# Gate groups and tensor products for the neighbours in the last body, and value weights by row tiles in the first

## The chip, the cores and the metric

One core of a Trainium2 chip runs the whole program. The metric is the device time of one execution in microseconds (us). Three executions of the kernel before took 1025.87, 1026.33 and 1027.24 us; the median is 1026.33.

## What is computed

The input x has 8 batches of 512 rows and 512 columns, in fp32. Each batch goes through a conditioning product with one of 32 weight matrices, an RWKV-like attention with 16 heads and chunks of 128 positions, a reaction-diffusion operator, and a mixture of 8 experts with capacity 512. Cut to what the change touches:

```python
h = einsum('bct,bcd->bdt', x, weights[subjects])
xx = shift(h) - h
r, k, v, g = (h + xx * maa_r) @ Wr.T, (h + xx * maa_k) @ Wk.T, (h + xx * maa_v) @ Wv.T, gelu((h + xx * maa_g) @ Wg.T)
y = chunked_linear_attention(r, k, v, decay, bonus)
x = x + (group_norm(y) * ln_w + ln_b) * g @ Wo.T
lap_x = (yp_x[:, :, :-2] - 2.0 * y + yp_x[:, :, 2:])
lap_y = (yp_y[:, :-2, :] - 2.0 * y + yp_y[:, 2:, :])
du_dt = zX * lap_x + zY * lap_y + zR * y * (1.0 - y)
logits = du_dt @ Wr + br
x = x + moe(du_dt, softmax(logits), W1, b1, W2, b2)
```

In the operator y is the x of the line above; its edges are reflected.

## The kernel before, in words

Five instruction streams are written by hand and meet only at semaphores: SP starts DMAs, TensorE multiplies, ScalarE (act) copies, rounds and computes functions, VectorE (dve) does the elementwise work, GpSimd (pool) does a decay product and the scatter DMAs. Every large product is split: both operands are rounded to a high part by ScalarE, VectorE subtracts it for the low part, and TensorE adds three products (L488 to L490, `split_product`), each of 128 by 512 columns. Products of plain fp32 operands are used where operands are not split. PSUM has eight banks, LOW[0..3] and HIGH[0..3].

The order is one of bodies, b = 0 to 9. Body b does the projections and the attention of batch b, the output product and residual of batch b-1, and the Laplacian and router of batch b-2. The projections go V, K, R, then the output product of b-1, then G. Each is made for four row tiles tt (contraction) and four column groups m, tt outside; the mixed operand of tile t = 4p + tt is made by `h_scaled` (L940), `mixed_tile` (L1271), `mix_high` (L951) and `mixed_low` (L1279) in turn, with a ring of four slots. Then come four chunks c: scores, transposes of k, product with the masked scores, one quarter of the next batch's conditioning product, variance, state products. In the last body (b = 7) there is no next batch, and `keep_at_work` (L713) fills that place with products of a tile of ones whose result nobody reads.

The first body. SP loads x and the conditioning weights of batch 0, then five weight matrices (`load_p`, L404), V first. VectorE centres V's weights over each head (L1628 to L1634). ScalarE rounds them (`p_high`, L964, after the tables of exponentials L919 to L926), then K's, and only then reads the conditioning product out of the banks (`h_evac`, L928). VectorE's `p_low` (L1285) does both low parts before the first mixed tile. R's weights are rounded after mix_hi 5, G's after V's banks are read out, Wo's at the end of the body. SP waits for R's low part before it loads the next batch; R's raw weights lie where that batch's x goes. After the last mixed tile VectorE finishes the decay tables (`tables`, L1251), wo_lo and the operands of the next conditioning product (`cond_low`, L1475) before the first mask (L1441). GpSimd waits for all tables and then stores zeros into the slots, 10 MB in ten DMAs.

The last body (b = 7). Batch 6's Laplacian is computed by VectorE in the four chunks, a row tile r at a time (`laplacian`, L1292 to L1323): a sum of the two column neighbours, their edge, the product lq * y (lq is made by ScalarE, `lap_factor`, L1009), and three multiply-adds for columns, upper row and lower row: six operations. In each chunk VectorE does the masks and kdec, `state_step` (L1453), `normalize` of the chunk before (L1488), in chunk 0 also the second half of batch 5's router (`router`, L1359), and the Laplacian at the end. Batch 5's transposes and router products lie between the G products (`between_g`). Normalisation 2 and deviation 2 are done in body 8, by VectorE after the last Laplacian.

Body 8. TensorE does the last variance, the transposes of batch 6's du (`du_transpose`, L545), its router products (`logits`, L593), and then the output product of batch 7, which waits for the low part of z. Then follow batch 7's Laplacian, router and scatter, and the experts, which wait for the scatter.

## Time and profile before

| | |
|---|---|
| median of three executions | 1026.33 us |
| the profiled execution's own time | 1026.46 us |
| its span | 1024.7 us |
| mean granted TensorE clock | 0.985 |
| TensorE busy | 988.1 us, 96% |
| VectorE busy | 730.0 us, 71% |
| ScalarE busy | 518.4 us, 51% |
| GpSimd busy | 132.3 us, 13% |

The span runs from the first to the last instruction of the profiled execution; the time of an execution holds 1.8 us more. Busy shares are means over stages with different limits, so the stretches around the change are read on their own. A matmul record's duration overlaps that of the next one; the pitch between starts says what one costs. An fp32 product shows as two records.

### The profile page before, as it was taken

The numbers are of one execution on the slowest core, as the hardware profiler recorded it, in microseconds if no ns is written. First come the engines' busy times: TensorE is split into PE (matmuls) and PEld (weight loads), VectorE is DVE, ScalarE is ACT, GpSimd is POOL, SyncE is SP. The second block draws the span as 40 slices with busy tenths as digits, with TensorE's granted clock in tenths as the row PEclk, the third lists the DMA queues.
The fourth block names the chain that finished last, engine by engine and source line by source line (L and its number), as shares of the span: only waits on it lengthen the run. The fifth ranks groups of instructions, "written<-read, shape, count | busy, mean of one in ns | idle before, by whom it ended". The sixth has DMA issues, their size and how long they took to land.

```text
span 1024.7 us, 18980 instructions
## 1 busy us (share of the span) xinstructions
PE 988.1 (96%) x7568; PEld 776.4 (76%) x7568; DVE 730.0 (71%) x1461; ACT 518.4 (51%) x843; POOL 132.3 (13%) x102
## 2 busy tenths in 40 slices
PE   8898999999999999999999999999989899999996
PEld 5685786688778868877886788688867778888884
DVE  3677853795879588778958895887699456474742
ACT  4774743573476338346734763483345244444421
POOL 0210010000300020011003000200201103241532
PEclk9899999999999999999999999999998899999998
DMA  9831004002300510130033005101603264858554
GB/s 304 347 130 64 2 1 144 2 1 95 133 2 1 171 58 1 57 140 34 1 103 126 2 1 184 45 0 42 247 24 144 84 225 92 257 101 249 124 91 53
DMA packets 38982, 99.38 MB, mean 97 GB/s; under 512 B 5890, under 2 KB 6146, under 8 KB 34802
## 3 DMA queue, kind: packets, MB, share of 16 engines
q1 hardware_dynamic: 29026, 70.37, 20.3%
q0 software_dynamic: 8864, 27.40, 10.2%
q8 instruction: 58, 0.95, 0.4%
q10 hardware_dynamic: 1008, 0.45, 0.2%
q14 instruction: 26, 0.21, 0.1%
HBM read 58.23 MB, written 35.78 MB: 92 GB/s over the span
## 4 chain that ended last, share of the span: by engine, by line
PE 78%; DVE 10%; DMA 6%; issue 2%; ACT 1%; SPq 1%; POOL 0%; POOLq 0%; DVEq 0%; ACTq 0%
PE bank L488 20%; PE bank L490 19%; PE bank L489 19%; PE bank L502 4%; DMA w_raw<-in_w 3%; PE bank L696 3%; PE bank L603 3%; PE bank L704 2%; PE bank L637 2%; PE bank L682 2%; DVE att L1444 2%; DMA b_sb<-in_b 2%; PE bank L561 1%; DMA att<-in_wproj 1%; PE bank L831 1%
## 5 line engine op out<-in xcount | busy, mean ns | idle before, releaser
L488 PE MATMUL bank<-mix_hi,p_hi 128*128 128x512 f32 x384 | 153.0, 399 | 0.0
L490 PE MATMUL bank<-mix_hi,p_lo 128*128 128x512 f32 x384 | 149.7, 390 | 0.0
L489 PE MATMUL bank<-mix_lo,p_hi 128*128 128x512 f32 x384 | 149.6, 390 | 0.0
L1715 POOL TENSOR_TENSOR rdec<-kr,rpow 128x512 f32<-128x512 f32 x24 | 31.5, 1325 | 592.5 <-PE bank L603 451.2
L1444 DVE TENSOR_TENSOR att<-bank,decay 128x512 f32<-128x512 f32 x128 | 81.3, 681 | 4.3 <-PE bank L696 4.3
L490 PEld LDWEIGHTS bank<-mix_hi,p_lo 128*128 128x128 f32 x384 | 72.1, 188 | 15.1
L488 PEld LDWEIGHTS bank<-mix_hi,p_hi 128*128 128x128 f32 x384 | 72.2, 188 | 13.4
L489 PEld LDWEIGHTS bank<-mix_lo,p_hi 128*128 128x128 f32 x384 | 72.3, 188 | 13.3
L962 ACT ACTIVATE mix_hi<-mixed_even 128x512 fp32r<-128x512 f32 x64 | 40.3, 630 | 79.5 <-DVE mixed_even L1276 54.1
L1763 POOL DMA_INDIRECT out_rows<-res,tok_i x32 | 60.6, 1892 | 143.8 <-DVE res L1677 136.4
L1276 DVE SCALAR_TENSOR_TENSOR mixed_even<-hs,maa_sb,mixed_even 128x512 f32<-128x512 f32 x64 | 47.9, 748 | 18.7 <-ACT mixed_even L948 18.3
L488 PE MATMUL bank<-p_hi,mix_hi 128*128 128x512 f32 x128 | 54.7, 427 | 5.4 <-DVE mix_lo L1282 5.4
L1282 DVE TENSOR_TENSOR mix_lo<-mixed_odd,mix_hi 128x512 fp32r<-128x512 f32 x64 | 45.6, 713 | 19.0 <-ACT mix_hi L962 19.0
L1472 DVE TENSOR_TENSOR w_lo<-w_raw,w_hi 128x2048 fp32r<-128x2048 f32 x16 | 36.6, 2290 | 29.0 <-ACT w_hi L938 22.6
L1181 ACT ACTIVATE sq<-bank 128x512 f32<-128x512 f32 x32 | 19.0, 594 | 72.2 <-PE bank L696 72.2
L1497 DVE SCALAR_TENSOR_TENSOR zt<-yc,lnwb,zt 128x128 f32<-128x128 f32 x128 | 55.3, 495 | 0.0
L1050 ACT ACTIVATE rdec<-bank 128x512 f32<-128x512 f32 x24 | 14.4, 599 | 79.5 <-PE bank L561 79.5
L502 PE MATMUL bank<-xw 128*128 128x512 f32 x112 | 53.4, 597 | 0.0
L948 ACT ACTIVATE mixed_even<-hs,maa_not 128x512 f32<-128x512 f32 x64 | 46.2, 721 | 12.4 <-DVE mix_lo L1282 12.1
L1668 DVE TENSOR_TENSOR ht_lo<-ht,ht_hi 128x512 fp32r<-128x512 f32 x32 | 22.2, 695 | 41.6 <-ACT ht_hi L1214 41.6
L488 PE MATMUL bank<-wo_hi,z_hi 128*128 128x512 f32 x128 | 51.1, 399 | 0.4 <-issue 0.4
L488 PE MATMUL bank<-xt_hi,w_hi 128*128 128x512 f32 x128 | 50.6, 396 | 0.5 <-DVE xt_lo L1662 0.5
(201 smaller groups left out, 2361.7 us busy)
## 6 DMA issues: line engine op xcount, KB each, us to landing
w_raw<-in_w SPq DMA_DIRECT2D x16, 1024.0 KB, 13.7
slots<-du POOLq DMA_DIRECT2D x8, 1032.0 KB
rows_sb<-slots SPq DMA_DIRECT2D x8, 1032.0 KB, 7.8
xw<-in_x SPq DMA_DIRECT2D x32, 256.0 KB, 3.1
xw<-in_wcond SPq DMA_DIRECT2D x32, 256.0 KB, 3.6
x1h<-in_x SPq DMA_DIRECT2D x8, 1024.0 KB, 4.8
out_rows<-x1h SPq DMA_DIRECT2D x8, 1024.0 KB
x1h<-x1h SPq DMA_DIRECT2D x16, 224.0 KB
```

Of the source, the lines that this page charges most:

```text
L488: pe.matmul(dst, lhs_hi, rhs_hi, start=start, stop=False)
L489: pe.matmul(dst, lhs_hi, rhs_lo, start=False, stop=False)
L490: return pe.matmul(dst, lhs_lo, rhs_hi, start=False, stop=stop)
L502: last = pe.matmul(dst[:], xw[:, 0, r, ms], xw[:, 1, r, :], start=False, stop=r == KT - 1)
L948: act.activation(mixed[t % 2][:], hs[:, tt, 1:T + 1], ACT.Copy, scale=maa_not[:, p, tt:tt + 1]).then_inc(s_scaled, 1)
L962: act.activation(mix_hi[:, t % RING, :], mixed[t % 2][:], ACT.Copy).then_inc(s_mhi, 1)
L1276: dve.scalar_tensor_tensor(m, hs[:, tt, 0:T], maa_sb[:, p, tt:tt + 1], m, ALU.mult, ALU.add).then_inc(s_mixed, 1)
L1282: dve.tensor_tensor(mix_lo[:, t % RING, :], mixed[t % 2][:], mix_hi[:, t % RING, :].bitcast(F32), ALU.subtract).then_inc(s_mix, 1)
L1444: dve.tensor_tensor(att[:, i, :], HIGH[i][:], decay[:, i, :, :].rearrange("p h q -> p (h q)"), ALU.mult).then_inc(s_mask, 1)
L1472: dve.tensor_tensor(w_lo[:, e, w, :, :], w_raw[:, e, w, :, :], w_hi[:, e, w, :, :].bitcast(F32), ALU.subtract).then_inc(s_wlo, 1)
L1497: dve.scalar_tensor_tensor(z_chunk(zt, c)[:, g], yc[:, c % 2, g * P:(g + 1) * P].rearrange("p (q r) -> p r q", r=KT), lnwb[:, 1, g:g + 1], ...
L1763: pool.indirect_dma_start(out, bass.IndirectOffsetOnAxis(tok_i[:, e, r:r + 1], 0), res[:, e, r, :], None, compute_op=ALU.add).then_inc(s_a ...
```

## The change

First body: V's weights are loaded, centred, rounded and split by row tiles (four DMAs, `centre`, `v_low`), each tile of V's product waits for its own low part, and the first four mixed tiles are made right behind that, one after the other. K's rounding comes after them on both engines, with the tables other than the decay ones behind it (`tables_rest`). R's and G's rounding come later in the body. `s_plo` thus no longer counts V.

Last body: G's product is made by column groups. Groups 0 and 1 stand around batch 5's transposes and router products, groups 2 and 3 in chunk 0 in place of the dummies; three of them use bank LOW[3] in turn. `neighbours` computes, in each chunk, the up, down, left and right terms of batch 6's Laplacian as products with diagonal tiles holding zX and zY, into LOW[3]; VectorE is left with lq * y and one sum. Deviation 2 and normalisation 2 move ahead of the last squares and the last Laplacian, the first w_lo moves into body 8. The core of the diff, where the changes of semaphore counts that follow from it are left out:

```diff
@@ SP @@
             load_xw(Step(0, 0))
-            load_p(PV_)
+            for kk in range(KT):
+                sp.dma_start(p_raw[PV_][:, kk, :], wproj[PV_].rearrange("(k p) o -> p k o", p=P)[:, kk, :]
+                             ).then_inc(s_wv_in[kk], 16)
@@ TensorE @@
             def project(b, p, banks, free, between=None):
-                pe.wait_ge(s_plo, p + 1)
+                if p != PV_:
+                    pe.wait_ge(s_plo, p)
                 for tt in range(KT):
+                    if p == PV_:
+                        pe.wait_ge(s_vlo, tt + 1)
...
+            def gate_group(b, m):
+                dst = (LOW[3], LOW[3], LOW[3], LOW[0])[m]
+                if m == 0:
+                    pe.wait_ge(s_pev, b.at(16, 4 * PG_))
+                elif m < KT - 1:
+                    pe.wait_ge(s_pev, b.at(16, 4 * PG_ + m))
+                ms = slice(m * P, (m + 1) * P)
+                for tt in range(KT):
+                    pe.wait_ge(s_mix, b.at(16, 4 * PG_ + tt + 1))
+                    ins = split_product(dst[:], p_hi[:, PG_, tt, ms], p_lo[:, PG_, tt, ms], mix_hi[:, tt, :],
+                                        mix_lo[:, tt, :], tt == 0, tt == KT - 1)
+                ins.then_inc(s_proj, 1)
...
+            def neighbours(b, n):
+                r = LAP_ORDER[n]
+                dst, y = LOW[3], x1h[:, r + 1, :]
+                if n == 0:
+                    pe.wait_ge(s_diag, 2)
+                    pe.wait_ge(s_x1, b.at(4, 4))
+                    pe.wait_ge(s_halo, b.at(96, 96))
+                    pe.wait_ge(s_pev, (b + 1).at(16, 16))
+                else:
+                    pe.wait_ge(s_lap, b.at(20, 5 * n))
+                pe.matmul(dst[:], diag[:, 1, :], x1h[:, r, :], start=True, stop=False, skip_group_check=True)
+                pe.matmul(dst[:], diag[:, 1, :], x1h[:, r + 2, :], start=False, stop=False, skip_group_check=True)
+                pe.matmul(dst[:, 1:D], diag[:, 0, :], y[:, 0:D - 1], start=False, stop=False, skip_group_check=True)
+                pe.matmul(dst[:, 0:D - 1], diag[:, 0, :], y[:, 1:D], start=False, stop=False, skip_group_check=True)
+                pe.matmul(dst[:, 0:D:D - 1], diag[:, 0, :], y[:, 1:D - 1:D - 3], start=False, stop=True,
+                          skip_group_check=True).then_inc(s_near, 1)
...
-                if b.exists():
+                if b.exists() and not is_last(b):
                     project(b, PG_, LOW, free_g, between_g)
+                elif b.exists():
+                    gate_group(b, 0)
+                    du_transpose(b - 2, 0)
+                    du_transpose(b - 2, 1)
+                    logits(b - 2, 0)
+                    du_transpose(b - 2, 2)
+                    logits(b - 2, 1)
+                    du_transpose(b - 2, 3)
+                    gate_group(b, 1)
+                    logits(b - 2, 2)
+                    logits(b - 2, 3)
...
-                    else:
-                        pe.wait_ge(s_pev, b.at(16, 16))
-                        keep_at_work(16)
+                    elif c == 0:
+                        gate_group(b, 2)
+                        gate_group(b, 3)
                     if c == 0 and (b - 2).exists():
                         prefix(b - 2)
+                    if is_last(b):
+                        neighbours(b - 1, c)
...
                 else:
-                    keep_at_work(8)
+                    neighbours(b - 1, KT - 1)
                 variance(b, KT - 2)
                 from_scores(b, KT - 1)
@@ ScalarE @@
-            p_high(PV_)
-            p_high(PK_)
-            act.wait_ge(s_not, 1)
...
+            for kk in range(KT):
+                act.wait_ge(s_wv, 3 * kk + 3)
+                act.activation(p_hi[:, PV_, kk, :], p_raw[PV_][:, kk, :], ACT.Copy).then_inc(s_vhi, 1)
+            act.wait_ge(s_not, 1)
+            h_evac(first, 0, LOW[0])
+            h_scaled(first, 0)
+            h_evac(first, 1, LOW[1])
+            mix_high(first, 0)
+            h_scaled(first, 1)
+            h_evac(first, 2, LOW[2])
+            mix_high(first, 1)
+            h_scaled(first, 2)
+            h_evac(first, 3, LOW[3])
+            mix_high(first, 2)
+            h_scaled(first, 3)
+            mix_high(first, 3)
+            p_high(PK_)
+            tables_rest()
...
                     mix_high(b, 7)
+                    if not before:
+                        p_high(PR_)
                     proj_evac(b, PV_, HIGH)
-                    if not before:
-                        p_high(PG_)
...
                     mix_high(b, 11)
+                    if not before:
+                        p_high(PG_)
...
+                if is_last(b):
+                    act.preload_act_table_set(GELU)
+                    gate_evac(b, 0, LOW[3])
+                    du_evac(b - 2)
+                    for m in range(1, KT):
+                        gate_evac(b, m, LOW[0] if m == KT - 1 else LOW[3])
+                    act.preload_act_table_set(EXP_LN)
...
                     if c == KT - 1:
+                        if is_last(b):
+                            deviation(b, KT - 2)
                         squares(b, c)
@@ VectorE @@
             def laplacian(b, n):
-                laplacian_terms(b, n)
-                laplacian_sums(b, n)
+                r = LAP_ORDER[n]
+                lqr = lq_of(b)[:, n % 2, :]
+                dve.wait_ge(s_lq, b.at(4, n + 1))
+                dve.tensor_tensor(lqr, lqr, x1h[:, r + 1, :], ALU.mult).then_inc(s_lap, 4)
+                dve.wait_ge(s_lap, b.at(20, 5 * n + 4))
+                dve.wait_ge(s_near, n + 1)
+                dve.tensor_tensor(du_of(b)[:, r, 0:D], LOW[3][:], lqr, ALU.add).then_inc(s_lap, 1)
...
+                    if c == KT - 1 and is_last(b):
+                        normalize(b, KT - 2)
                     if is_last(b):
                         laplacian(b - 1, c)
...
+            centre(0)
+            centre(1)
+            v_low(0)
+            centre(2)
+            v_low(1)
+            centre(3)
+            v_low(2)
+            v_low(3)
+            for t in range(KT):
+                mixed_tile(Step(0, 0), t)
+                mixed_low(Step(0, 0), t)
             p_low(PK_)
-            for t in (0, 2):
-                mixed_tile(Step(0, 0), t)
-                mixed_tile(Step(0, 0), t + 1)
-                mixed_low(Step(0, 0), t)
-                mixed_low(Step(0, 0), t + 1)
```

`centre(kk)` is the old reduction, scaling and subtraction for 128 by 512 elements, `v_low(kk)` the low part of that tile, `gate_evac` the old Gelu of one group.

## Rows read from the trace of the kernel before

**Rows 1.** The page, part 1: busy us (share of the span) xinstructions

```profile
PE 988.1 (96%) x7568; PEld 776.4 (76%) x7568; DVE 730.0 (71%) x1461; ACT 518.4 (51%) x843; POOL 132.3 (13%) x102
```

**Rows 2.** Timeline of TensorE, start: start us, us, what, [idle before]

```profile
10.34 14.00 PE L813 MATMUL bank<-xw 128*128 128x512 f32 x32 [1.15 <-DMA xw<-in_wcond]
...
29.75 0.77 PE L488 MATMUL bank<-p_hi,mix_hi 128*128 128x512 f32 x1 [5.41 <-DVE mix_lo L1282]
...
43.30 0.39 PE L488 MATMUL bank<-mix_hi,p_hi 128*128 128x512 f32 x1
```

**Rows 3.** Stretches: busy us (x) of PE, PEld, DVE, ACT, POOL; PEclk; DMA share; GB/s

```profile
28.30:35.10 6.80, 5.35 (x13) 4.22 (x14) 5.77 (x9) 5.95 (x10) 5.78 (x10) 0.50 0.86 325
...
164.90:168.30 3.40, 1.71 (x37) 1.40 (x37) 1.93 (x3) 3.37 (x6) 0.00 (x0) 1.00 0.65 188
...
168.30:171.70 3.40, 3.40 (x9) 2.49 (x8) 2.49 (x4) 1.25 (x1) 0.00 (x0) 0.50 0.98 393
...
772.40:779.20 6.80, 6.41 (x25) 5.76 (x25) 5.17 (x23) 2.12 (x5) 0.00 (x0) 0.50 0.00 0
```

**Rows 4.** Timeline of VectorE, start

```profile
16.18 2.29 DVE L1630 TENSOR_REDUCE sq<-att 128x64 f32<-128x2048 f32 x1 [4.13 <-DMA att<-in_wproj]
...
28.91 0.69 DVE L1282 TENSOR_TENSOR mix_lo<-mixed_even,mix_hi 128x512 fp32r<-128x512 f32 x1
```

**Rows 5.** Timeline of ScalarE, start

```profile
16.97 1.26 ACT L924 ACTIVATE rpow<-yc,rate_p 128x128 f32<-128x128 f32 x4
...
22.88 1.89 ACT L970 ACTIVATE p_hi<-zt 128x2048 fp32r<-128x2048 f32 x1
...
24.68 0.58 ACT L932 ACTIVATE hs<-bank 128x512 f32<-128x512 f32 x1
...
25.29 0.72 ACT L948 ACTIVATE mixed_even<-hs,maa_not 128x512 f32<-128x512 f32 x1
...
28.25 0.63 ACT L962 ACTIVATE mix_hi<-mixed_even 128x512 fp32r<-128x512 f32 x1 [1.00 <-DVE mixed_even L1276]
```

**Rows 6.** Timeline of VectorE, end of the first body

```profile
66.41 1.39 DVE L1282 TENSOR_TENSOR mix_lo<-mixed_odd,mix_hi 128x512 fp32r<-128x512 f32 x1 [2.51 <-ACT mix_hi L962]
...
81.23 0.69 DVE L1444 TENSOR_TENSOR att<-bank,decay 128x512 f32<-128x512 f32 x1
```

**Rows 7.** Timeline of TensorE, last body

```profile
709.55 0.39 PE L488 MATMUL bank<-mix_hi,p_hi 128*128 128x512 f32 x1
...
728.09 3.74 PE L716 MATMUL bank<-ones 128*128 128x128 f32 x32
...
742.74 0.61 PE L659 MATMUL bank<-v_sb,kdec 128*32 128x32 f32 x32 [1.89 <-DVE kdec L1450]
```

**Rows 8.** Timeline of VectorE, last body

```profile
733.87 0.18 DVE L1408 TENSOR_REDUCE rs<-lg 128x4 f32<-128x32 f32 x1
...
737.67 0.69 DVE L1306 TENSOR_TENSOR xw<-x1h 128x510 f32<-128x510 f32 x1
...
741.32 0.68 DVE L1444 TENSOR_TENSOR att<-bank,decay 128x512 f32<-128x512 f32 x1
...
745.88 1.12 DVE L1492 SCALAR_TENSOR_TENSOR yc<-yc,lnwb,sq 128x128 f32<-128x128 f32 x4
746.92 1.52 DVE L1497 SCALAR_TENSOR_TENSOR zt<-yc,lnwb,zt 128x128 f32<-128x128 f32 x4
...
752.00 0.68 DVE L1444 TENSOR_TENSOR att<-bank,decay 128x512 f32<-128x512 f32 x1
```

**Rows 9.** Timeline of ScalarE, last body

```profile
740.90 0.69 ACT L1187 ACTIVATE sq<-bank,eps 128x512 f32<-128x512 f32 x1 [3.51 <-PE bank L704]
```

**Rows 10.** Timeline of TensorE, ahead of the last output product

```profile
767.51 1.97 PE L561 MATMUL bank<-cst,xw 128*128 128x128 f32 x16 [0.27 <-DVE xw L1322]
...
770.21 4.94 PE L603 MATMUL bank<-rw_sb,kr 128*128 128x8 f32 x32 [0.73 <-ACT kr L1050]
...
775.53 0.76 PE L488 MATMUL bank<-wo_hi,z_hi 128*128 128x512 f32 x1 [0.39 <-issue]
```

More of the change, by code:

```diff
@@ L139, in build @@
         slot_i = sb("slot_i", [P, 2, KT], I32)
+        diag = sb("diag", [P, 2, P])
         b1_sb = sb("b1_sb", [P, E, KT])
@@ L223, in build @@
         s_wp = [sem(f"s_wp{i}") for i in range(5)]
+        s_wv_in = [sem(f"s_wv_in{i}") for i in range(KT)]
+        s_vhi = sem("s_vhi")
+        s_vlo = sem("s_vlo")
         s_resid = sem("s_resid")
@@ L597, in logits @@
                         pe.wait_ge(s_sd, (b + 1).at(4, 3))
-                    elif not is_last(b):
+                    elif not is_last(b) and not is_last(b + 2):
                         pe.wait_ge(s_x1, (b + 1).at(4, 3))
@@ L1068, in body @@
                     mix_high(b, 4)
-                if before:
+                if before and now:
                     deviation(b - 1, KT - 2)
@@ L1096, in body @@
                     mix_high(b, 9)
+                if before and now:
+                    z_high(b - 1, 1)
                 if before:
-                    z_high(b - 1, 1)
+                    z_high(b - 1, 2)
                 if is_last(b - 1):
                     du_evac(b - 2)
-                if before:
-                    z_high(b - 1, 2)
                 if now:
@@ L1127, in body @@
                         p_high(4)
-                for r in range(2):
+                if is_last(b):
[5 more added lines that the diff above has]
+                    act.preload_act_table_set(EXP_LN)
+                for r in range(2 if not is_last(b) else 0):
                     if lap:
@@ L1132, in body @@
                         cond_high(b + 1, r)
-                if now:
+                if now and not is_last(b):
                     proj_evac(b, PG_, LOW)
@@ L1507, in body @@
                     mixed_low(b, 5)
-                    if not before:
-                        p_low(PR_)
                     mixed_tile(b, 6)
@@ L1513, in body @@
                     z_low(b - 1, 0)
+                if before and now:
                     normalize(b - 1, KT - 2)
@@ L1525, in body @@
                     if not before:
[L1526 removed]
+                        p_low(PR_)
                     mixed_tile(b, 8)
@@ L1541, in body @@
                     mixed_low(b, 11)
+                if now and not before:
+                    p_low(PG_)
                 if lap:
@@ L1572, in body @@
                         p_low(4)
+                if is_last(b):
+                    for a in range(2):
+                        dve.tensor_scalar(diag[:, a, :], ident, zs[:, a, B - 2:B - 1], None, ALU.mult).then_inc(s_diag, 1)
                 if before and now:
```

95 lines of the change are left out of this document (50 added, 45 removed).

## The prediction

> **What bounds the kernel now.** I read the page's busy times first: TensorE is busy for 988.1 of 1024.7 us [rows 1], so a change pays only where TensorE stands still, computes at half clock, or does work that could go. Then TensorE's timeline, for the largest hole. It is at the start: the conditioning product ends at 24.3, the first V product starts at 29.75, after 5.41 us of waiting for VectorE's mix_lo [rows 2]. The table of stretches adds that the granted clock is 0.50 from 28.3 to 35.1 [rows 3], so the first products come 0.43 us apart and not 0.227 (48 products take 13.55 us from 29.75 to 43.30 [rows 2]). VectorE and ScalarE [rows 4, 5] show why: the whole V weights arrive at 16.16, are centred and split as one block, then K's, before the first mixed tile. The end of that body shows whether an early start is kept: VectorE goes without a rest from the last mix_lo (66.41) through tables, wo_lo and cond_low to the first mask at 81.23 [rows 6].
>
> The last body starts its G product at 709.55, which I call T0. TensorE's rows there hold 16 dummy products in each of three chunks (3.74 us) and still a wait of 1.89 us for VectorE's kdec [rows 7]; VectorE's rows are closed up, and a Laplacian row takes 737.67 to 741.32, 3.65 us [rows 8]. So that body goes at VectorE's pace. Its end is a chain of transposes (767.51), router products (770.21) and the output product (775.53) [rows 10].
>
> **First body, part by part.** The V weights come as four DMAs. SP issues three more, at about 0.5 us each; they and K's transfer queue behind xw anyway. With 1 MB landing at 16.16, quarters land at 14.1, 14.8, 15.5 and 16.2 if the queue keeps their order, all at 16.2 if not. The Trainium skill (DMA: Bandwidth & Descriptors, Queues, rings and completion order) says descriptors of one ring are consumed in order: by that, the staggered landing. No row here shows the order within one tile's load.
>
> I take the staggered landing, because the conditioning product, fed row by row through four such loads of the same queue, ran from 10.34 without a hole (14.0 us for its 32 records [rows 2]); the other end puts V 1.5 us later.
>
> Centring a quarter is a reduction (2.29/4, so 0.6), a short scaling (0.2) and a subtraction priced like the reduction, 1.5 us with hops; its low part is 0.7 [rows 4]. Four of both make 8.8 us, and VectorE has V ready at 23.1. The first bank of the conditioning product is complete at about 21.8 (24.3 less three products of 0.86). ScalarE rounds the fourth quarter until 22.5, so hs starts at 22.4 and not 24.68; then 0.58 + 0.72 + 0.7 + 0.63 + 0.69 with hops of 0.03 to 0.1 [rows 4, 5]: V starts at 26.1, 3.6 us earlier. The wait is then 1.8 us. Half clock followed 4 us of stillness before, so I take the full clock: V ends at 37.0, 6.3 earlier.
>
> Little of that is kept. K needs its weights (ScalarE 1.9, VectorE 2.3) and its first mixed tile; ScalarE does the weights after mix_hi 3 and then the six table activations (1.26 for rpow, 1.6 in all [rows 5]), which used to lie at 16.8, where they cost nothing. K starts at 38.0. The later rounding of the R and G weights (4 us each over the two engines) hides behind K and R, where TensorE has 10.9 us each. But the mix chain of both engines closes up, as their work is the same and TensorE comes earlier: mix_lo 13 comes at 59.4, mix_hi 14 at 61.1, and only then does ScalarE empty R's banks. G starts at 61.7, not 59.8; before it was 65.1 (43.30 plus two products of 10.9). So 3.4 us there. VectorE's last mix_lo ends at 65.0 against 67.8 [rows 6], the chain behind it is unchanged, and the masks are 2.8 us earlier. **I take 2.8.** Bounds: 1.3 with V late, 3.6 + 2.4 = 6.0 if nothing behind V binds. GpSimd's zero fills wait for the tables too and start at about 35 instead of 28; their 10 MB end near 62, before the next xw loads (64.6), so they cost nothing; were they late, the loads would share bandwidth. Later bodies are bound by order, not by absolute times, and carry the 2.8.
>
> **Last body, part by part.** Moving the G groups changes the order, not the amount. Until the first chunk's dummies begin TensorE has 18.5 us from T0 (728.09 [rows 7]); this stays. The 16 dummies become five products for the neighbours: four of 0.86 (an fp32 product of 512 columns [rows 2]) and one of two columns, 3.6 us; bounds 3.4 and 4.5, as no row has one of 511 columns at an odd start. With 0.4 us for the last Gelu the state product ends at T0+23.2, as now. Gelu's table load leaves the path. VectorE does the second half of batch 5's router (733.87 to 737.67, 3.8 us) and now a Laplacian of two operations, 1.45 instead of 3.65 [rows 8]: chunk 1's mask starts at T0+29.2 instead of T0+31.8.
>
> But the products for the neighbours have a single bank. Those of chunk 1 wait until VectorE has read chunk 0's; TensorE has scores (1.2), transposes (0.5) and the product with the masks (1.0) left, is through at T0+25.9 and stands 3.3 us. Queued behind them are the variance, the state product and, through these, VectorE's own state step. Chunk 1 is then a ring: neighbours 3.6, variance 0.9, deviation two passes of 0.7 [rows 9], normalisation 2.5 [rows 8], Laplacian 1.4, plus 1.0 if an operation meets GpSimd's r_decay (the mix_lo at 66.41 took 1.39, not 0.69 [rows 4, 6]): 10.8, against 10.7 now (mask at 741.32 to mask at 752.00 [rows 8]). Chunk 2 takes 9.9; chunk 3's mask starts at T0+50.0. Variance 2 ends at T0+54.5, its deviation at T0+55.9, its normalisation, now ahead of the last Laplacian, at T0+58.4, the Laplacian at T0+59.9. Transposes (1.9) and router products (3.4 at full clock) end at T0+65.2. z is ready at T0+65.0: after the Laplacian two z_lo (1.3), the last normalisation (2.5), then z_hi and z_lo (1.4). Now the output product starts at 775.53, T0+66.0 [rows 10]. **Gain 0.8.** What else moves there: batch 5's transposes and router products now stand between two G groups in banks of their own, and TensorE waits some 0.4 us once for ScalarE to empty the first; the state product thus ends at T0+23.2 to 23.6, and I take the first, as TensorE changes less often between short and long products; that router's end comes 5 us sooner, but VectorE then waits for the state product, so nothing comes of it. ScalarE does deviation 2 before the last squares and delays them by 0.4. The first w_lo moves ahead of the last router half, into time in which VectorE has nothing; the two diag tiles take 0.2 each before the residual; the memset's new place is behind the masks, when all G groups are done.
>
> **The clock.** The dummies kept TensorE at work. After a wait of 1.69 us with scores and transposes around it (164.9 to 168.3), 3.4 us at 0.50 followed [rows 3]. The new wait of 3.3 us is longer, so I expect one such stretch, over the neighbours of chunk 1: 3.4 us at half clock, **1.6 lost**. The wait before chunk 2's, 2.1 us, I take as held.
>
> Sum: 2.8 + 0.8 − 1.6 = 2.0. The profiled execution took 1026.46 (span 1024.7), 0.13 above the median; from 1026.33 this gives **1024.3**.
>
> **Rivals.**
> Slower: the clock is also low through the transposes and router products ahead of the output product. Before those, TensorE will have waits of 1.5 and 1.9 us with one variance between. Transposes take 1.9 more. The router products took 4.94 for 32 with the fall at 772.4 inside [rows 3, 10], the last ten 2.7 us, so 0.25 each, 8 us for all, 4.5 more; 6.4 together, on top of the forecast: 1030.7. It decides if the granted clock is 0.50 from about T0+60. For it: this trace's fall came at this same place, with shorter waits. Against it: the fall came only after the transposes. The Trainium skill (TensorE: Matmul & The Clock Gate, Part 4: PE-mode transpose) says transposes do not count as work that keeps the clock up; by that rule 1030.7 is the likelier end. The trace leaves it open.
> Clock held everywhere: 1022.7; against it stands the 3.3 us wait.
> The whole early start kept (6.0, because K and G do not wait): 1021.1; against it the ScalarE and VectorE sums above.
> Early start mostly lost (V quarters land together, or the mix chain is slower): gain 1.3, 1025.8.
>
> **How the numbers follow.** A measurement of this kernel can tell about 0.2%, 2.05 us. Forecast 0.35, split by its own spread at that bound: faster 0.19, same 0.16. Slower rival 0.27: slower 0.25, same 0.02. Clock held 0.16, faster. Early start kept 0.08, faster. Mostly lost 0.14: same 0.11, slower 0.03. Sums: faster 0.43, same 0.29, slower 0.28. The range runs from 1020.5 (the kept start with part of the clock's price back) to 1030.7. The forecast's own range is 1023.0 to 1025.8.
>
> **What would show it.** The first V product at 26.1 with the clock at 1.00; a wait of about 1 us before K and 2 before G; the first mask at 78.4. In the last body: a wait of 3.3 us before the second neighbours, a stretch of 0.50 on them, and the output product 65 to 67 us after G's first product; 71 would be the slower rival. It is wrong if V waits for its weights, if neighbour products take over 1 us each, or if the masks of chunk 1 come later than 31.8 us after G's start.

## The result, and the profile after

The changed kernel takes **1030.91 us** (median of 5 executions, 1028.79 to 1033.48) against 1026.33 (median of 5, 1024.64 to 1027.85) measured beside it. The ratio is 1.0044, 95% interval 1.003 to 1.0058: 4.5 us slower, give or take 1.5, where 1024.3 was forecast. The profiled execution is one of the quicker ones, 1029.5 us with a span of 1027.7, 3.0 above that of before. Of its stretches (busy us of PE, PEld, DVE, ACT, POOL; granted clock; DMA share; GB/s) these are the ones with the clock at half:

```profile
27.10:30.50 3.40, 3.40 (x10) 2.62 (x9) 2.06 (x4) 2.89 (x5) 0.00 (x0) 0.50 0.02 5
78.30:81.70 3.40, 3.40 (x7) 2.40 (x8) 3.40 (x7) 0.00 (x0) 0.00 (x0) 0.50 0.56 227
737.00:740.40 3.40, 3.40 (x5) 1.31 (x4) 2.44 (x5) 0.00 (x0) 2.54 (x3) 0.51 0.90 339
750.70:754.10 3.40, 3.40 (x5) 1.34 (x4) 1.58 (x3) 0.00 (x0) 0.00 (x0) 0.50 0.00 0
771.20:774.60 3.40, 3.26 (x16) 3.26 (x17) 3.40 (x11) 1.83 (x4) 0.00 (x0) 0.50 0.66 214
778.00:781.40 3.40, 3.40 (x13) 2.82 (x12) 2.32 (x16) 0.46 (x2) 0.00 (x0) 0.50 0.00 0
805.30:812.10 6.80, 5.64 (x26) 5.64 (x27) 3.48 (x26) 2.79 (x5) 1.44 (x2) 0.50 0.04 15
```

The kernel before had four, at 28.3, 168.3, 772.4 and 803.2 (three of them in [rows 3]); both have one more at the very end. The reader is to see which are new: the one at 78.3 over a conditioning tile, those at 737.0 and 750.7 over neighbour products, and the one at 771.2 over the transposes ahead of the output product. In each of them TensorE is busy nearly all the time, with work that others wait for.

**First body.** VectorE's timeline (start, duration, what, idle before) against [rows 4, 6]:

```profile
13.94 0.69 DVE L1726 TENSOR_REDUCE sq<-att 128x16 f32<-128x512 f32 x1 [1.55 <-DMA att<-in_wproj]
...
64.45 1.40 DVE L1369 TENSOR_TENSOR mix_lo<-mixed_odd,mix_hi 128x512 fp32r<-128x512 f32 x1 [1.78 <-ACT mix_hi L1031]
...
79.27 0.68 DVE L1534 TENSOR_TENSOR att<-bank,decay 128x512 f32<-128x512 f32 x1
```

and TensorE's, against [rows 2]:

```profile
26.40 0.47 PE L498 MATMUL bank<-p_hi,mix_hi 128*128 128x512 f32 x1 [2.02 <-DVE mix_lo L1369]
...
27.24 0.63 PE L498 MATMUL bank<-p_hi,mix_hi 128*128 128x512 f32 x1
...
62.58 0.47 PE L498 MATMUL bank<-mix_hi,p_hi 128*128 128x512 f32 x1 [1.68 <-ACT kr L1075]
...
78.30 0.76 PE L498 MATMUL bank<-z_hi 128*128 128x512 f32 x1 [1.28 <-DVE mix_lo L1569]
...
83.15 0.46 PE L712 MATMUL bank<-v_sb,kdec 128*32 128x32 f32 x32
```

VectorE starts on the first quarter of V at 13.94 and on the second at 15.48, without a wait for it, while the whole block was in use from 16.18 before: these two did not land together with the last. The Trainium skill's rule of ring order (DMA: Bandwidth & Descriptors, Queues, rings and completion order) agrees with that. V starts at 26.4, 3.35 earlier, but after a wait of only 2.02 us the clock is at half from 27.1 to 30.5. The first mask is 1.96 us earlier than in [rows 6], the first state product only 0.83 (before it came at 83.98), since the tile at 78.30 ran at half clock. The fall at 168.3 did not come in this execution, which is 1.7 us of the 2.6 by which G of the last body then starts earlier.

**Last body.** TensorE's timeline, against [rows 7, 10]; G starts at 706.93, my T0:

```profile
706.93 0.39 PE L498 MATMUL bank<-mix_hi,p_hi 128*128 128x512 f32 x1
...
736.51 1.57 PE L621 MATMUL bank<-x1h,diag 128*128 128x512 f32 x2 [3.37 <-DVE xw L1387]
...
741.88 1.10 PE L759 MATMUL bank<-sq,cst 128*128 128x512 f32 x2
742.91 0.46 PE L712 MATMUL bank<-v_sb,kdec 128*32 128x32 f32 x32
...
749.34 1.13 PE L621 MATMUL bank<-x1h,diag 128*128 128x512 f32 x2 [2.26 <-DVE xw L1387]
...
771.34 3.53 PE L590 MATMUL bank<-cst,xw 128*128 128x128 f32 x16 [1.81 <-DVE xw L1387]
774.71 3.83 PE L650 MATMUL bank<-rw_sb,kr 128*128 128x8 f32 x32
778.39 0.78 PE L498 MATMUL bank<-wo_hi,z_hi 128*128 128x512 f32 x1
```

VectorE's, against [rows 8], with the masks of chunks 1, 2 and 3:

```profile
736.37 0.68 DVE L1534 TENSOR_TENSOR att<-bank,decay 128x512 f32<-128x512 f32 x1
...
749.20 0.68 DVE L1534 TENSOR_TENSOR att<-bank,decay 128x512 f32<-128x512 f32 x1
...
761.08 2.47 DVE L1534 TENSOR_TENSOR att<-bank,decay 128x512 f32<-128x512 f32 x4
```

Chunk 1's mask comes 29.4 us behind T0 (forecast 29.2) and TensorE waits 3.37 us (forecast 3.3). Then the two part. The neighbours take 5.4 us, from 736.51 to 741.88, of which 3.4 are at half clock, the ring of chunk 1 takes 12.8 us (736.37 to 749.20), the clock falls over chunk 2's neighbours too, and the output product starts 71.5 us behind T0, where before had 66.0 and the forecast said 66.8 with the clock's price. The first expert's transposes then start 1.48 us later. The kernel before, and the changed one:

```profile
820.84 1.97 PE L831 MATMUL bank<-cst,rows_sb 128*128 128x128 f32 x16 [1.44 <-DMA b_sb<-in_b]
```

```profile
822.32 1.97 PE L899 MATMUL bank<-cst,rows_sb 128*128 128x128 f32 x16 [1.47 <-DMA b_sb<-in_b]
```

From there to the end the work is the same, and yet it took 203.9 us before and 205.4 now. So of the 3.0 us between the two spans, half comes behind all that the prediction priced.

### The profile page after: what moved, and what is told of

Its sections match the earlier page's. It is cut to its first block, busy times and chain, and to the rows that moved or that the text cites. A ratio compares the mean times of both kernels' runs of the same rounds, so it can differ in the third digit from the quotient of the medians.

```text
span 1027.7 us, 18873 instructions
## 1 busy us (share of the span) xinstructions
PE 990.7 (96%) x7496; PEld 770.2 (75%) x7496; DVE 724.0 (70%) x1459; ACT 518.8 (50%) x846; POOL 130.9 (13%) x102
## 4 chain that ended last, share of the span: by engine, by line
PE 78%; DVE 8%; DMA 7%; ACT 3%; issue 2%; SPq 1%; POOL 0%; POOLq 0%; DVEq 0%; ACTq 0%
PE bank L498 19%; PE bank L500 18%; PE bank L499 18%; PE bank L512 4%; DMA w_raw<-in_w 3%; PE bank L751 3%; PE bank L759 3%; PE bank L650 3%; DMA b_sb<-in_b 3%; PE bank L688 2%; PE bank L737 2%; PE bank L590 1%; PE bank L881 1%; PE bank L899 1%; DMA xw<-in_wcond 1%
## 5 line engine op out<-in xcount | busy, mean ns | idle before, releaser
L1582 DVE SCALAR_TENSOR_TENSOR yc<-yc,lnwb,sq 128x128 f32<-128x128 f32 x128 | 39.5, 370 | 17.8 <-ACT sq L1276 17.8
L500 PE MATMUL bank<-wo_hi,z_lo 128*128 128x512 f32 x128 | 51.0, 398 | 0.0
## 6 DMA issues: line engine op xcount, KB each, us to landing
w_raw<-in_w SPq DMA_DIRECT2D x16, 1024.0 KB, 13.6
```

Source lines behind the costliest of these rows:

```text
L500: return pe.matmul(dst, lhs_lo, rhs_hi, start=False, stop=stop)
L1582: dve.scalar_tensor_tensor(y, y, lnwb[:, 0, g:g + 1], sq[:, c % 2, g * P:(g + 1) * P], ALU.mult, ALU.mult).then_inc(s_nrm, 1)
```

## The experiments

All of them compute the whole reference. Each was timed beside the kernel before; the ratio is to that, and 0.001 is 1.03 us. Idle matmuls are products of ones, 0.23 us each, into a bank that is free at that time; nothing reads them.

**The two parts apart, e1 and e2.** e1 is the kernel before with the first-body part, e2 with the last-body part.

```diff
# e1
-            p_low(PV_)
-            p_low(PK_)
+            centre(0)
+            centre(1)
+            v_low(0)
...
# e2
+                    gate_group(b, 0)
...
+                    if is_last(b):
+                        neighbours(b - 1, c)
...
```

> The kernel before with the first-body part alone (value weights by row tiles, later rounding); the last body is that of before. Theory A (the profile of the changed kernel: first mask 1.96 us earlier, first state product only 0.83 us earlier because the tile of the conditioning product ran at half clock): faster by 0.8 to 2.0 us, 1024.3 to 1025.5 against 1026.3. Rival B (in most executions the clock falls in the value products and again at the conditioning tile and takes all of it): 1026 to 1027. In both, the last body's G product starts at 706.9 to 709.5 of the span.

> The kernel before with the last-body part alone (gate groups moved, neighbour products). Theory A (the profile of the changed kernel: output product 71.6 us behind the start of the last G product, where before had 66.0, and the first expert transpose 4.1 us later by the same count): slower by 4 to 5.5 us, 1030.3 to 1031.8. Rival B (the last body is near even, and the first body's new falls of the clock are what costs): 1026 to 1028.

e1: 1027.9 us, ratio 1.0016 (1.0004 to 1.0028), slower by 1.6, which is beyond B too. e2: 1032.2, ratio 1.0052 (1.0025 to 1.008), slower by 5.3, as A said. So the loss is in the last-body part, and the first-body part alone, which was to bring 2.8, brings nothing. e1's profile shows its masks 2.2 us earlier (79.07) and the output product 4.2 earlier (771.29; 1.7 of these are the fall at 168.3, absent in this execution), and yet a span 0.8 longer. Its stretches behind the attention:

```profile
796.70:806.90 10.20, 8.46 (x40) 8.37 (x40) 6.16 (x29) 2.79 (x5) 1.99 (x1) 0.50 0.00 0
820.60:824.00 3.40, 3.40 (x13) 2.91 (x12) 3.31 (x5) 1.68 (x4) 0.00 (x0) 0.50 0.90 318
```

That is 13.6 us at half clock where before has 6.8 from 803.2. TensorE's waits for the experts' inputs are 4.2 us in three where before has 1.8 in two. The 6.8 us more at half clock cost up to 3.4; with 2.4 of waits that is 5.8, against the 5.0 given back. The lead is 4.2 us at the output product, 1.5 at the first expert's transposes (819.37), and gone at the end. All of this is one execution's; that it is typical for e1 is not shown.

The two profiles hold something else. e1 has the changed kernel's first body, with an unfilled wait of 2.20 us ahead of the value products, and its clock stayed up:

```profile
26.46 0.47 PE L493 MATMUL bank<-p_hi,mix_hi 128*128 128x512 f32 x1 [2.20 <-DVE mix_lo L1292]
```

```profile
26.50:33.00 6.50, 6.50 (x29) 5.40 (x30) 3.92 (x6) 4.83 (x8) 0.00 (x0) 1.00 0.02 3
```

e2 has its last body, and stayed up behind the longest wait of the ring, where only chunk 2's neighbours met a fall:

```profile
739.17 1.12 PE L613 MATMUL bank<-x1h,diag 128*128 128x512 f32 x2 [3.17 <-DVE xw L1377]
```

```profile
739.20:743.00 3.80, 3.80 (x11) 1.89 (x12) 2.90 (x5) 0.00 (x0) 2.88 (x4) 1.00 0.95 354
```

So the length of a wait does not settle by itself whether a fall follows; the same place falls in one execution and not in another.

**The clock held, e3.** Idle matmuls in four waits of the changed kernel. The last of them stand behind a wait for the last masks, which is left out here.

```diff
+            keep_at_work(8, HIGH[3])                      # ahead of the value products
+                        if c > 0:                         # ahead of neighbours(b - 1, c)
+                            pe.wait_ge(s_sq, b.at(8, 2 * c))
+                            keep_at_work((0, 9, 4)[c], LOW[(c - 1) % 2])
+                    keep_at_work(7, HIGH[3])              # body 8, behind variance(b - 1, KT - 1)
```

> The changed kernel with idle matmuls (0.23 us each) in four of its waits: 8 before the value products, 9 before the neighbours of chunk 1, 4 before those of chunk 2, 7 before the transposes of the output product; nothing else. They write banks that are free. Theory A (what was lost is the granted clock behind each wait; the falls at 27.1, 737.1, 750.7, 771.2 and 778.0 of the profile cost 1.7 us each where TensorE sets the pace): the neighbours take 3.6 us instead of 5.4 in both chunks, the transposes 1.9 to 2.0 instead of 3.5, and the time is 1023.5 to 1026. Rival B (TensorE's speed does not matter there, as it waits for VectorE anyway, the ring of waits is longer for its order): the clock comes back and the time is 1029 to 1031.

1024.38 us, ratio 0.9986 (0.9975 to 0.9996): 1.4 us faster than before, and 6.0 below the changed kernel by the ratios, give or take 1.8, though TensorE got 28 products more. The profiled execution is the fastest of twelve. TensorE's timeline:

```profile
734.93 2.27 PE L771 MATMUL bank<-ones 128*128 128x128 f32 x18 [1.20 <-ACT yc L1275]
737.10 1.13 PE L621 MATMUL bank<-x1h,diag 128*128 128x512 f32 x2
...
741.81 0.46 PE L712 MATMUL bank<-v_sb,kdec 128*32 128x32 f32 x32
...
768.57 1.97 PE L590 MATMUL bank<-cst,xw 128*128 128x128 f32 x16 [0.27 <-DVE xw L1393]
770.37 3.74 PE L650 MATMUL bank<-rw_sb,kr 128*128 128x8 f32 x32
773.96 0.77 PE L498 MATMUL bank<-wo_hi,z_hi 128*128 128x512 f32 x1
```

Each place comes out as A said: neighbours in 3.7 us, transposes in 1.97. From this G start (707.50) the masks of chunks 1 to 3 lie at 29.5, 40.6 and 50.8 us, the output product at 66.5; the forecast without the clock's price had 29.2, 40.0, 50.0 (chunk by chunk as told) and 65.2. So the clock was what the forecast had mis-sized in the last body, and the rest of that body by 1.3 us. In the rows the clock's price is 1.7 us for the neighbours of chunk 1, 1.7 for those of chunk 2 and 1.6 for the transposes, 5.0 together. Of the 6.6 us between the two spans 4.3 stand at the first expert's transposes (818.00); 2.3 come behind it, in the experts, which took 203.1 us here.

**One place at a time, e13 to e15.** The same lines, of one place each.

> The changed kernel with idle matmuls in the ring alone: 9 before the neighbours of chunk 1, 4 before those of chunk 2. Theory A (the falls at 737.1 and 750.7 lie on the path of the ring and cost 1.8 us each, 5.4 us for neighbours that take 3.6): 1026.5 to 1028, 3 to 4.5 us faster than the changed kernel's 1030.9. Rival B (TensorE waits for VectorE in the ring anyway, so only a part comes through): 1029 to 1030.5.

> The changed kernel with 7 idle matmuls ahead of the transposes before the output product, and nowhere else. Theory A (that fall costs 1.6 us in the transposes, 3.53 for 1.97, and in some executions more in the router products): 1027.5 to 1029.5. Rival B (the clock falls there whatever is filled in that one wait, as the router products of 8 columns follow): 1030 to 1031.

> The changed kernel with 8 idle matmuls before the value products of the first body, and nowhere else. Theory A (the fall in the value products costs 1.7 us and all of it reaches the end): 1028.5 to 1029.5. Rival B (what is won in the first body is given back behind the attention, as with e1, e7 and e8): 1030 to 1031.

| | median, range | ratio, interval | to the changed kernel's 1.0044 |
|---|---|---|---|
| e13, ring | 1025.0, 1023.7 to 1033.6 | 1.0004, 0.9982 to 1.0025 | -4.1 us |
| e14, transposes | 1028.95, 1025.4 to 1030.7 | 1.0019, 1.0006 to 1.0032 | -2.6 us |
| e15, value products | 1033.85, 1026.8 to 1036.2 | 1.0055, 1.0036 to 1.0074 | +1.1 us |

The three differences are known to about 2.6, 2.0 and 2.4 us; they sum to -5.6 against e3's -6.0. The ring and the transposes each carry a part (A both times, by the ratios); which carries more is not settled, and they are not independent, as e13's profile has its transposes at full clock behind a wait that nothing fills:

```profile
768.94 1.96 PE L590 MATMUL bank<-cst,xw 128*128 128x128 f32 x16 [1.80 <-DVE xw L1390]
```

Of the value products no gain shows: e15 lies above both theories, its difference within the two intervals. Four profiled executions with that wait unfilled (e1, e4, e13, e14: 1.7 to 2.2 us) ran them at 1.00 anyway. e15's own profiled execution, the slowest of twelve with a span of 1034.2, shows the far end of what the unfilled places can cost. TensorE's timeline:

```profile
773.04 3.68 PE L590 MATMUL bank<-cst,xw 128*128 128x128 f32 x16 [1.81 <-DVE xw L1388]
776.50 6.84 PE L650 MATMUL bank<-rw_sb,kr 128*128 128x8 f32 x32
```

and the stretch:

```profile
772.10:789.20 17.10, 16.16 (x64) 15.10 (x65) 9.78 (x42) 6.73 (x12) 0.00 (x0) 0.50 0.18 63
```

The half clock lasts 17.1 us here, from the wait ahead of the transposes through these, the router products and the start of the output product. This is the slower rival as the prediction described it, in full. The Trainium skill (TensorE: Matmul & The Clock Gate, Part 4: PE-mode transpose) says that transposes do not count as busy time of TensorE in the way of other products and that the full clock does not engage for them; this stretch agrees with it, as the clock did not come back over them. But in e3 transposes and router products ran 5.4 us at full clock (1.97 and 3.74 us) behind seven idle matmuls. There the measurement differs from the page, and it decides: transposes did not bring down a clock that was up when they started.

**What stands queued behind the neighbours, e4.** TensorE's order alone is changed.

```diff
-                    if is_last(b):
-                        neighbours(b - 1, c)
                     if c > 0:
                         variance(b, c - 1)
                         state_ready(b, c)
                     state_product(b, c)
                     if c > 0:
                         from_state(b, c)
+                    if is_last(b):
+                        neighbours(b - 1, c)
```

> The changed kernel with the neighbour products of chunks 1 and 2 moved on TensorE behind the variance, state product and state-times-query product of their chunk (chunk 0: behind its state product). Theory A' (the cost lies in what stands queued behind the neighbours: variance and state product wait 7 us for them, so the normalisation and the next Laplacian come late, 12.8 us a chunk): chunks of 9 to 10 us, the output product 5 to 7 us earlier than in the changed kernel, 1022 to 1026. Rival B' (the chunk is bound by TensorE at half clock in whatever order): no better than 1029. Rival C': the first Laplacian comes late, since the neighbours of chunk 0 now wait for the state product; then the gain is 1 us smaller.

1022.2 us, ratio 0.9956 (0.9936 to 0.9976): 4.5 us faster than before, 9.0 below the changed kernel, give or take 2.5, as A'. The profiled execution, 1027.51 us, is the slowest of eleven. TensorE's timeline:

```profile
734.56 1.12 PE L759 MATMUL bank<-sq,cst 128*128 128x512 f32 x2 [1.20 <-ACT yc L1269]
735.62 0.46 PE L712 MATMUL bank<-v_sb,kdec 128*32 128x32 f32 x32
...
737.01 1.12 PE L621 MATMUL bank<-x1h,diag 128*128 128x512 f32 x2
...
764.16 3.67 PE L590 MATMUL bank<-cst,xw 128*128 128x128 f32 x16 [1.81 <-DVE xw L1387]
767.63 6.83 PE L650 MATMUL bank<-rw_sb,kr 128*128 128x8 f32 x32
774.32 0.77 PE L498 MATMUL bank<-wo_hi,z_hi 128*128 128x512 f32 x1
```

The state product of chunk 1 comes at 735.62 instead of 742.91, the wait of 3.37 us is gone, and the masks lie 10.05 and 9.6 us apart (733.61, 743.66, 753.24) instead of 12.8 and 11.9. The output product was only 4.1 us earlier, not 5 to 7, since 17 us of half clock, from 762.8 on, lay over the work ahead of it here too. C' did not come: the state product of chunk 0 ran at 726.36 and the neighbours right behind it, from 726.87 on.

**Order and clock together, e5, with e6, e9 and e12 around it.**

```diff
# e5, against e4 (8 more ahead of the value products, as in e3)
+                    pe.wait_ge(s_mask, (b - 1).at(16, 16))
+                    keep_at_work(6, HIGH[3])
                     variance(b - 1, KT - 1)
+                    keep_at_work(7, HIGH[3])
# e6, against e5
-                        if is_last(b):
-                            deviation(b, KT - 2)
-                    if c == KT - 1 and is_last(b):
-                        normalize(b, KT - 2)
# e12, against e5
                         logits(b - 2, k)
+                        if k < KT - 1:
+                            keep_at_work(2, HIGH[3])
```

In e6 both stand in body 8 again. e9 is e5 with the first body of before, without its eight idle matmuls.

> e4_order with idle matmuls in three of its waits: 8 before the value products of the first body, 6 before the last variance of the attention, 7 before the transposes of the output product. Theory A (in e4 a stretch of 17 us at half clock, from 762.8 to 779.9, lay over the transposes, the router products and the output product, and cost what its rows show against full clock: transposes 3.67 for 1.97, router products 6.83 for 3.7, some products 0.63 for 0.40): the stretch goes, the output product starts near 770 instead of 774.3, the median falls by 2 to 5 us to 1017 to 1020, and the runs lie closer together than e4's 1018.0 to 1027.5. Rival B (the fall over the router products comes with those products themselves, 128 columns or fewer each, whatever was ahead): the stretch stays and the time is 1021 to 1023.

e5: **1017.32 us, ratio 0.9909 (0.9894 to 0.9925)**, 9.3 us faster than the kernel before, and the fastest of all. As A said the output product starts at 770.53 and the executions lie close (1016.9 to 1020.8), though there are only four, of which the profiled one is the slowest. TensorE's timeline, to be set beside e4's:

```profile
765.23 1.96 PE L590 MATMUL bank<-cst,xw 128*128 128x128 f32 x16 [0.27 <-DVE xw L1391]
767.03 3.64 PE L650 MATMUL bank<-rw_sb,kr 128*128 128x8 f32 x32
770.53 0.48 PE L498 MATMUL bank<-wo_hi,z_hi 128*128 128x512 f32 x1
```

> e5_order_fill with the deviation and the normalisation of chunk 2 back behind the last Laplacian, as in the kernel before. Theory A (VectorE's wait of 4.5 us for that deviation stands ahead of the last Laplacian and holds the transposes): the transposes start 3 to 4 us earlier, the output product 0 to 3 us earlier, as its low parts then end last; 1 us faster than e5 give or take 1. Rival B (the low parts of z set the output product's start in both): no difference from e5, or 1 us slower.

e6: 1023.87, ratio 0.9965 (0.995 to 0.9979), 5.7 us behind e5; both theories missed. Its timeline:

```profile
764.58 1.91 PE L590 MATMUL bank<-cst,xw 128*128 128x128 f32 x16
768.17 4.21 PE L650 MATMUL bank<-rw_sb,kr 128*128 128x8 f32 x32 [1.68 <-ACT kr L1130]
772.24 0.77 PE L498 MATMUL bank<-wo_hi,z_hi 128*128 128x512 f32 x1
```

The transposes come 0.65 us earlier, not 3 to 4. Then TensorE waits 1.68 us, as ScalarE's eviction of the transposed tiles stands behind a z_hi that now waits for the late normalisation, and the clock falls at 771.2, over the last router products and the output product. So in this order the normalisation moved ahead is right.

> e5_order_fill without the first-body part of the change: the first body is that of the kernel before, with no idle matmuls in it; the last body is e5's. Theory A (the first-body part is worth its 2 us in the first body once the last body lets it through): 1019 to 1020.5, about 2 us behind e5. Rival B (as e1, e7 and e8 suggest, 2 us won in the first body are given back between the output product and the end): within 1 us of e5, 1016.5 to 1018.5.

e9: 1022.77, ratio 0.9963 (0.9952 to 0.9975), 5.5 us behind e5; more than A. Its granted clock is lower (the mean of an execution lies near 0.986 for e9 and near 0.992 for e5), its profile having 6.8 us at half from 26.6 and 3.4 from 166. But the first body's lead is not what parts the two profiles: the output product starts at 770.35 in e9 and 770.53 in e5, the first expert's transposes at 815.83 and 815.98, and all of the 2.4 us between the spans comes behind that. What parts them there, and which share is the weights' order and which the eight idle matmuls, is open.

> e5_order_fill with 2 idle matmuls (0.46 us) between each two of the four groups of router products ahead of the output product, 1.4 us more work on TensorE. Theory A (the fall that e5 still shows from 771.4 to 778.2, over the output product, follows the router products of 8 columns, and goes with wider products among them): the output product starts 1.4 us later at full clock and ends 2 us earlier, so 1016 to 1017. Rival B (the fall stays): 1018.5 to 1019.

e12: 1019.08, ratio 0.994 (0.9926 to 0.9954), 3.2 us behind e5. The clock in its profile is at 1.00 from 763.1 to 779.0, so the fall over the output product did go, as A said, but the time is B's: the 1.4 us of extra work were not earned back, and 1.8 more were lost, within what the intervals leave.

**The last-body part split, e10 and e11.**

```diff
# e10, against e2
-                    if is_last(b):
-                        neighbours(b - 1, c)
+                    else:
+                        pe.wait_ge(s_pev, b.at(16, 16))
+                        keep_at_work(16)
# e11, against before
-                        keep_at_work(16)
+                    if is_last(b):
+                        neighbours(b - 1, c)
```

> The kernel before with the gate groups, the router products and transposes, and the normalisation, evictions and splits moved as in the change, but with the Laplacian of the last body on VectorE and the idle matmuls of chunks 1 to 3 kept (those of chunk 0 give way to two gate groups); first body as before. Theory A (the loss comes with the neighbours, their bank and their place; the gate groups cost nothing): 1024 to 1027. Rival B (the gate groups carry part of it, as the next chunk's work stands behind them and the output product comes later): 1028 to 1030.

> The kernel before with the neighbours' tensor products alone, in the change's place and bank, in place of the idle matmuls; G product, routing, normalisation and first body as before. Theory A (the neighbours carry the whole loss of the last body): 1029 to 1034, the output product 3 to 6 us later than in the kernel before, and falls of the clock over the neighbours of chunks 1 or 2. Rival B (it is the two together): 1026 to 1028.

e10: 1027.4, ratio 1.0008 (0.9988 to 1.0028), no difference that shows, just above A's range and below B's. e11: 1032.72, ratio 1.0069 (1.0054 to 1.0084), slower by 7.1 us; in its profile the neighbours of chunk 1 last from 738.72 to 745.35, 6.6 us. That is A. The neighbours, in one bank and ahead of variance and state product and in place of the idle matmuls, carry the whole loss.

**The first body's gain, e7 and e8.**

```diff
# e7, against e1 (e8, against before: 22, and 5 ahead of the last variance)
+            keep_at_work(8, HIGH[3])
             pe.wait_ge(s_cst, n_cst)
```

> e1_first_only with 8 idle matmuls before the value products and nothing else. Theory A (e1's loss of 1.4 us against the kernel before, in spite of a first body 2.2 us ahead, comes of runs in which the clock fell in the value products after the 2 us wait): 1025 to 1026.3, 1.5 to 3 us faster than e1. Rival B (the loss lies behind the attention, in the expert phase, where e1's profile gave back 5 us between the output product and the end): within 1 us of e1, 1027 to 1028.5.

> The kernel before, unchanged but for idle matmuls in two of its waits: 22 in the 5.4 us before the value products, 5 before the last variance of the attention. Theory A (its own two falls of the clock, in the value products and from 772.4 on over the router products and the output product, go): 1.7 to 5 us faster, 1021 to 1024.5. Rival B (only the first fall goes, as in the last body the waits are many and short): 1.5 to 3 us faster in the first body, 1023.5 to 1025. If neither helps: 1026.5.

e7: 1026.84, ratio 1.0001 (0.9989 to 1.0013). e8: 1025.82, ratio 0.9998 (0.9987 to 1.001). e7 lies 1.5 us below e1 by the ratios, within the two intervals and between the ranges of A and B, and so does not tell one from the other. e8 is the case in which neither helps: its output product is 3.8 us earlier than in the kernel before (771.69), and its span 0.4 shorter. With the last body of before, an earlier arrival brought nothing measurable three times (e1, e7, e8). In all three profiles the experts took longer than the 203.9 us of before (206.1, 205.0, 205.1), though nothing in them was changed; e16's took 205.6, so one profile of each kernel does not say whether the early arrival is the cause.

**A split beside the scatter, e16.** In the changed kernel `w_low(Step(0, 0), 0, 0)`, a subtraction of 2.29 us on VectorE, no longer lies beside the first indirect scatter; here it is moved alone.

```diff
+                    w_low(Step(0, 0), 0, 0)
                 if is_last(b - 2):
                     router(b - 2, 0)
                     router(b - 2, 1)
-                    dve.wait_ge(s_pv, 16 * B)
-                    w_low(Step(0, 0), 0, 0)
```

> The kernel before with one instruction of VectorE moved: the first low split of the first expert's weights (2.29 us), which lies beside the first indirect scatter, stands ahead of the last router work as in the changed kernel. Theory A (the scatter's start, 2.15 us beside that split and 0.96 without, is on the path to the first expert): 1.2 us faster, 1025.1. Rival B (the end hangs on the expert weights' transfers, not on that start): 1026.3 as before.

1025.59, ratio 0.9993 (0.998 to 1.0006): told neither from no change nor from A's 1.2 us. GpSimd's timeline of the kernel before

```profile
807.74 2.15 POOL L1735 DMA_INDIRECT slots<-du,slot_i  x1 [19.89 <-ACT du L1059]
```

and of e16

```profile
808.28 0.96 POOL L1734 DMA_INDIRECT slots<-du,slot_i  x1 [21.71 <-ACT du L1059]
```

show the scatter's issue 1.2 us shorter all the same.

## Why the prediction was wrong

- **First body, arithmetic: near.** V at 26.4 for 26.1, G at 62.6 for 61.7 (a wait of 1.7 for "about 2"), the last mix_lo's end at 65.85 for 65.0, the mask 1.96 us earlier for 2.8. Half clock over V took away the wait ahead of K, for which about 1 us was forecast, and with it cost little. (The bound of 6.0 adds 2.4 us for the half clock of before; the prediction's own 13.55 less 10.9 make 2.65, and 6.3.)
- **First body, "so I take the full clock": half right.** In the changed kernel's profile the half clock came after 2.02 us of waiting; in those of e1, e4, e13 and e14, with waits of 1.7 to 2.2 us at the same place, it did not. Holding it there brought the end nothing that shows (e15).
- **"Later bodies are bound by order and carry the 2.8": failed.** They carry it as far as the output product; the end does not show it (e1 +1.6 us, e7 and e8 within 0.1%). The sum stops at the output product, and what lies behind it was taken as fixed; the experts alone took 203.0 to 206.1 us from one profile to another.
- **Last body, arithmetic: near.** The gain of 0.8 was a loss of 0.5 with the clock held (e3: 66.5 for 65.2): chunks 1 and 2 took 0.2 to 0.3 us more each, and the last variance, normalisation and Laplacian the rest.
- **"One such stretch, over the neighbours of chunk 1; the wait before chunk 2's, 2.1 us, I take as held": this is the step that failed,** and with it the sum. Two stretches in the ring and one over the transposes came even in an execution 1.4 us under the median; filled, they give back 5.0 us in the rows and 6.0 in the time (e3), where the sum had 1.6. I had [rows 3] with a fall behind a wait of 1.69 us and used it for the longer wait alone, though the second wait and the one ahead of the transposes (forecast 2.1 and 1.9) were longer than it too. Nor is the length of the wait a rule: e2 kept its clock behind 3.17 us. Of the 6.6 us between 1024.3 and 1030.91 the clock makes 4.4 by e3; the other 2.2 are what e3 still lacks of the forecast's 3.6, of which its profile shows 0.7 at G's start (2.1 us earlier than before for 2.8) and the 1.3 of the last body.
- **The slower rival, 0.27, 1030.7: the time was hit by luck, 0.2 us off, and its place was right in part.** It put 6.4 us on transposes and router products, and filling the wait ahead of them gave back 2.6. The transposes did run at half clock; the router products did so in some executions (e4, e15), in others (the changed kernel's profile, 3.83 us) not. The rest of the loss lay in the ring and behind it.
- **What the sum never priced:** the choice of putting the neighbours ahead of variance and state product. The prediction named the queue and took its ring of 10.8 us as equal to the 10.7 of before. e4 shows that it was a choice: 9 us less for the same instructions in another order.

**Settled:** the neighbours' part makes the loss, by its place on TensorE and the clock behind its waits and ahead of the transposes. **Open:** why the first body's 2 us do not reach the end with the last body of before, how e9's 5.5 us divide, what makes the unchanged experts take up to 3 us more in one profile than in another, and what decides whether a given wait is followed by a fall.

## What to carry to other kernels

Dummy products that keep an engine at work are part of what the kernel is tuned on: whoever replaces them with real work that waits for another engine can pay for the clock at every wait, not at the longest alone. Price each wait that is no shorter than the smallest seen to be followed by a fall, and take the sum as one end of a range, since a fall comes in one execution and not in the next. Before a product that must wait for a bank goes into an in-order queue, list what stands behind it and put whatever is ready ahead of it. And follow a gain from its place to the last instruction before it enters a sum.

## What the runs showed of the hardware that I had not expected

- Waits of 1.3 to 2.3 us of TensorE were followed by 3.4 us at half clock (1.28 at 78.3, 2.02 at 27.1, 2.26 at 750.7 in the changed kernel), and idle matmuls worth 0.9 to 2.1 us kept it at 1.00 at 27.1, over both neighbours and over the transposes (e3's profile). But waits of 2.20 us (e1) and 3.17 us (e2) at the same places were not followed by a fall.
- The time of one kernel goes with the granted clock of the execution: e4 took 1017.95 us at 0.992 and 1027.51 at 0.980; e2 1025.15 at 0.988 and 1036.83 at 0.975. e5's four lie within 3.9 us, e4's eleven within 9.6; that the waits filled in e5 are what narrows the spread is likely, but not shown.
- GpSimd's issue of an indirect scatter took 2.15 us beside a 128x2048 subtraction of VectorE, and 0.96 without it.
